# A recommender network on one core: one bag chunk moved behind the middle tile's last features, and idle matmuls before the last tile's last two chunks

### Which function is being tuned?

```python
pooled = emb_table[x].sum(axis=2)              # x: 512 x 26 x 8, table: 125000 x 64
feat = pooled.reshape(512, 1664)
for w1, b1, w2, b2 in layers:                  # hidden 1024, 1024, 512
    h = relu(feat @ w1 + b1)
    feat = relu(h @ w2 + b2 + feat)
return sigmoid(feat @ lin_w + lin_b)
```

### What was edited?

`REDUCED` for the pair of 32-row tiles loses one chunk: chunk 9 of the last tile is added after the middle tile's last features instead of ahead of them. In the first product of the last tile, three matmuls of the identity by 512 columns of a w2 that lies on chip are issued before chunk 11 and three before chunk 12. They write `acc[0]`, which that product of the last tile doesn't use (its sums are in `acc[2]` and `acc[3]`).

```diff
 REDUCED = {(128, 128): [0, 2, 2, 1], (128, 64): [0, 4, 4, 1], (64, 64): [0, 3, 2, 0], (64, 32): [0, 6, 4, 1],
-           (32, 32): [3, 4, 3, 0]}
+           (32, 32): [3, 4, 2, 0]}
...
+BUSY = {11: 3, 12: 3}
...
                 for i, (at, s) in enumerate(steps):
+                    if tile.last and p == 0 and s == 0:
+                        for _ in range(BUSY.get(at, 0)):
+                            nc.tensor.matmul(acc[0][:, :], ident, w2[1][:, 0, 0:512], start=True, stop=True)
                     if tile.late and p == 0 and s == 0 and at == tile.bag_units[0]:
                         multiply_last(ALL[t - 1])
```

### What did one profiled run look like?

One profiled execution on the slowest core, in us unless ns is written; L12 is line 12 of the kernel. 1 busy time (PEld: TensorE's weight loads), 2 busy tenths in 40 slices (PEclk: granted clock), 3 DMA queues, 4 the chain that ended last, 5 costly groups with the idle time before them and its releaser, 6 DMA issues.

```text
span 1072.2 us, 14565 instructions
## 1 busy us (share of the span) xinstructions
PE 571.0 (53%) x3845; PEld 322.5 (30%) x3845; DVE 128.8 (12%) x156; ACT 136.9 (13%) x420; POOL 774.0 (72%) x824
## 2 busy tenths in 40 slices
PE   0000304005999912102799960300599998998688
PEld 0000101002546501001345630100254654457455
DVE  0100101001012111010020220100101120111111
ACT  0000000000212300000121220000021232232312
POOL 6777777777777777777777777777777777777720
PEclk9999956556999965655899995655699999999979
DMA  9942311132262531311443613131236257779893
GB/s 360 392 120 28 105 29 27 27 105 75 76 213 74 176 106 29 106 28 31 121 142 98 222 28 106 27 107 27 72 99 203 59 201 255 249 272 344 306 348 130
DMA packets 66312, 148.13 MB, mean 138 GB/s; under 512 B 20327, under 2 KB 20470, under 8 KB 66230
## 3 DMA queue, kind: packets, MB, share of 16 engines
q1 hardware_dynamic: 36220, 103.09, 26.7%
q0 software_dynamic: 26240, 26.92, 12.4%
q10 hardware_dynamic: 3770, 17.19, 4.2%
HBM read 147.13 MB, written 0.00 MB: 137 GB/s over the span
## 4 chain that ended last, share of the span: by engine, by line
POOL 68%; issue 23%; PE 7%; DMA 1%; ACT 0%; DVE 0%; POOLq 0%; ACTq 0%
POOL rows L481 67%; PE acc L746 6%; POOL slot L481 1%; DMA rows<-table,idx_all 1%; PE turned L687 1%; PE acc L706 0%; DMA idx_all<-idx 0%; ACT by_batch L560 0%; DVE bags L507 0%; ACT hidden L568 0%; POOLq L327 0%; PE lin_ps L792 0%; PE turned L673 0%; DVE feat L515 0%; PE turned L695 0%
## 5 line engine op out<-in xcount | busy, mean ns | idle before, releaser
L481 POOL DMA_INDIRECT rows<-table,idx_all x808 | 762.5, 944 | 249.1 <-issue 244.9
L746 PE MATMUL acc<-slot,feat 128*32 128x128 f32 (+4 forms) x1404 | 251.2, 404 | 37.0 <-ACT feat L552 33.0
L746 PE MATMUL acc<-w_sb,hidden 128*128 128x416 f32 (+3 forms) x1280 | 241.0, 439 | 8.6 <-ACT hidden L573 5.2
L675 PE MATMUL turned<-consts,bags 128*128 128x128 f32 x39 | 10.5, 406 | 436.8 <-DVE bags L507 419.1
L746 PEld LDWEIGHTS acc<-slot,feat 128*32 128x32 f32 (+2 forms) x1404 | 132.2, 154 | 132.1 <-issue 81.2
L507 DVE TENSOR_REDUCE bags<-rows 128x128 f32<-128x1024 f32 (+2 forms) x75 | 90.8, 1228 | 536.4 <-DMA rows<-table,idx_all 536.4
L746 PEld LDWEIGHTS acc<-w_sb,hidden 128*32 128x32 f32 (+2 forms) x1280 | 118.9, 146 | 102.7 <-issue 79.0
L675 PEld LDWEIGHTS turned<-consts,bags 128*128 128x128 f32 x39 | 6.4, 198 | 444.7 <-DVE bags L507 329.5
L515 DVE TENSOR_TENSOR feat<-turned,feat 128x384 f32<-128x384 f32 (+4 forms) x72 | 31.8, 446 | 359.2 <-PE turned L687 326.0
L552 ACT ACTIVATE feat<-turned 128x512 f32<-128x512 f32 (+4 forms) x23 | 9.1, 398 | 453.3 <-PE turned L675 426.2
L560 ACT ACTIVATE by_batch<-acc 128x416 f32<-128x416 f32 (+4 forms) x88 | 39.5, 448 | 182.0 <-PE acc L746 180.1
(11 more groups left out here) (25 smaller groups left out, 79.6 us busy)
## 6 DMA issues: line engine op xcount, KB each, us to landing
slot<-w SPq DMA_DIRECT2D x138, 512.0 KB
slot<-table SPq DMA_DIRECT2D x960, 0.2 KB
slot<-w SPq DMA_DIRECT2D x58, 256.0 KB
w_sb<-w ACTq DMA_DIRECT2D x2, 6656.0 KB, 38.7
rows<-table,idx_all POOLq DMA_INDIRECT x808, 2.5
slot<-table ACTq DMA_DIRECT2D x576, 0.2 KB
rows<-w SPq DMA_DIRECT2D x14, 512.0 KB, 8.4
w_sb<-w ACTq DMA_DIRECT2D x1, 3328.0 KB, 60.2
```

The source lines that it names most:

```text
L481: nc.gpsimd.indirect_dma_start(place, None, table_d, bass.IndirectOffsetOnAxis(ap=idx_all[:, chunk.index + g:chunk.index + g + 1], axis=0) ...
L675: last = nc.tensor.transpose(out, bag, ident)
L746: last = nc.tensor.matmul(sum_of(tile, p, s)[j * m:(j + 1) * m, 0:blocks[s].width], source[:, k], weights[:, column:column + blocks[s].width],
```

### How long did it take before?

| | before |
|---|---|
| median of 3 runs | 1073.22 us (1072.53 to 1074.06) |
| profiled execution's time, its span | 1074.11 us, 1072.2 us |
| busy: PE, POOL, ACT, DVE | 53%, 72%, 13%, 12% |
| mean granted TensorE clock | 0.821 |
| chain that ended last: POOL, issue, PE, DMA | 68%, 23%, 7%, 1% |

### What did the forecast say?

The prediction took bag arrivals, set by GpSimd's gathers, to pace the last tile's first product, then TensorE's chain. Clock gain 3.1 less lateness 2.2 gave 0.9, or 2.7 at full clock; weighed, 1.5 us: 1071.7 us, range 1069.6 to 1074.3.

### Did it help?

About level: a run takes 0.25% more time than it did.

| | before | after |
|---|---|---|
| median of 13 runs each, same chip | 1073.87 us (1071.92 to 1074.93) | 1075.60 us (1073.98 to 1077.86) |
| ratio, 95% interval | | 1.0025 (1.0017 to 1.0033) |
| profiled execution's time, its span | 1074.11, 1072.2 us | 1074.94, 1073.0 us |
| mean granted TensorE clock | 0.821 | 0.825 |

By the ratio the kernel is slower by 0.25%, about 2.7 us; the medians of the table differ by 1.7 us, the means of the same runs by 2.5. The runs of after lie in two groups, seven from 1074.0 to 1075.6 us and six from 1076.7 to 1077.9 us; the profile is of the lower group. The runs of before spread over 3 us as well, and its profile (1074.11 us) is above their median, so the two spans alone (0.8 us apart) understate the loss.

What follows compares the result with a forecast made beforehand.

Steps and rivals of the forecast that it cites:

- The move of chunk 9 is worth nothing by itself: Before the middle tile's last features: removing a roughly 5 us stall gains about nothing, since GpSimd's gathers set the later wait.
- Lateness of 2.2 us: Last tile's first product: six idle products and chunk 11 end at 1034.5 us, 2.2 us after bag 12.
- Bag 11 a little later because weights are fetched earlier: Last tile's gathers: bags 11 and 12 still come at about 1025.7 and 1032.3 us, or a little later.
- The case that the prediction feared: Bag 11 2 us late, all six idle products at half clock (11.1 us), chunk 12 near 1040; end about 1078 us.
- A gain of 3.1 us from the clock: After the two waits, until about 1040.3 us: TensorE's work at 0.50 clock takes about 3.1 us less at full level.
- The two cases weighed against each other: Clock at the idle products' start: half gains 0.9 us, full gains 2.7; weighed about two to one for half.
- the full-clock case: Clock already full when the idle products start: the six end at 1032.7 us, gain 2.7; the less likely, about one to two.

### Why was the prediction wrong?

The prediction was 1071.7 us, a gain of 1.5; measured was 1075.6 us, a loss of 0.25% against the kernel before on the same chip. The main cause is that six idle products are more than the wait for bag 12 holds (bag 12 is the last tile's last chunk, 12, added up by VectorE, and bag 11 the one before): they keep TensorE busy for 4.7 us after bag 12 is ready, and three of them are pure delay. With only the three ahead of chunk 11 the kernel took 1072.85 us (ratio 1.0003), with only the three ahead of chunk 12 it took 1072.27 us (0.9989), and in the trace of each TensorE was at the upper clock afterwards; with all six it lost 0.25%. Each ratio is to the kernel before run beside it.

- **The move of chunk 9 is worth nothing by itself: right.** The move alone took 1073.64 us, ratio 1.0005 (0.9996 to 1.0014), although TensorE's stall of 6.11 us fell to 0.82. The end hangs on bag 12, whose gathers GpSimd issues one every 1.25 us with the chunk moved as without; the idle time went to the waits for bags 11 and 12.
- **Lateness of 2.2 us: mis-sized, measured 4.67 us.** This is the step that failed: with 4.67 the sum, 3.1 us of clock less 2.2 of lateness, turns from a gain of 0.9 into a loss of 1.6. The prediction started the six idle products at 1026.7 us, once bag 11 was in at 1025.7; they started at 1028.77. Bag 11 came at 1027.13 (+1.4 us), and turning it and multiplying chunk 10 took 1.6 us at the lower clock, from 1027.19 to 1028.77, instead of 1.0. From there the six and chunk 11 took 7.2 us, where the sum had 7.8. Bag 12 came 0.9 us earlier than in the first profile, mostly because its last gather began 0.7 us earlier, which added to the lateness. By the prediction's own sum the first three and chunk 11 would have been done at 1031.7 us, before bag 12 at 1032.3: all the lateness was the second three's, and what they would bring was not asked. (One reading under that sum was off too: in the kernel before, the clock rose nearer 5 than 4 us after TensorE resumed at 1018.61, as its mean of 0.62 from 1022 to 1024 us says.)
- **Bag 11 a little later because weights are fetched earlier: the direction right, the size not in the sum.** With the chunk moved, bag 11 was added 5.6 to 6.4 us after its last gather began, in five executions; with the chunk left in place 4.2 to 5.2 us, in three. (Each gather follows the one before by 1.25 us, so chunk 11's last begins 5.0 us before the last of all.) For bag 12 there is no such difference, 5.4 to 5.5 against 5.4 to 5.8 us. Whether the DMA queues are the reason stays open. The first two profiles would fit it (393 GB/s from 1024 to 1026 us in the changed kernel, 323 in the one before), but the other traces show 371 and 378 without the move and 374 to 389 with it. The case that the prediction feared, bag 11 2 us later, all six at the lower clock and 1078 us, came only in part: bag 11 was 1.4 us later, but the clock rose during the first three.
- **A gain of 3.1 us from the clock: right against the profile that it was read from, not against every execution.** From taking up bag 12 to the next features the changed kernel needed 1044.31 - 1036.01 = 8.30 us, against 11.33 in the first profile of the kernel before. But a second execution of that kernel, without any idle product, held the clock at 1.00 there and needed 8.41 us. One profile was taken for all executions, and it was one in which the clock fell. From taking up bag 12 to the end of the span the changed kernel needed 37.0 us, against 39.9 and 37.8 in the two executions of the kernel before: a gain of 2.9 us against the one, of 0.8 us against the other.
- **The two cases weighed against each other** (the clock low or full when the idle products begin) both came out on the gaining side because the gain was held fixed at 3.1 and the start at 1026.7 us. With the six idle products and without the move both blocks ran at the upper level, but they began at 1029.33, bag 12 was taken up 2.92 us late where the full-clock case had 0.4, and the kernel took 1074.60 us (ratio 1.0019).

Net, by the traces, from the end of bag 12's addition to the end of the span: 39.9 and 37.9 us in the kernel before, 41.7 and 42.8 with all six idle products, 38.5 with only those ahead of chunk 11, 39.3 with only those ahead of chunk 12. So six cost 1.7 to 4.9 us, depending on which executions are set against each other; measured was 2.7. Whole spans compare less well: the last gather began anywhere from 1025.39 to 1027.38 us in the eight traces (1025.53 and 1027.38 in the two kernels with three idle products), and that moves the end as well.

### What carries over to other kernels?

Filler that keeps an engine's clock up should end before the thing that the engine waits for arrives, or be late by less than the clock gives back. Count its length from the latest start and the slower clock, and stop at the smallest amount that brings the clock, since every filler instruction past that is delay at full price. Before paying for a gain that hangs on the clock, look at more than one execution: the fall of the clock that one profile shows may not be in the next. And a long stall taken out ahead of a wait that another engine sets moves the idle time, it doesn't shorten the kernel.

### What did the runs show of the hardware that was not expected?

The same program got a different clock in different executions: after bag 12 the kernel before ran at 0.50 for 6 us in one and at 1.00 throughout in another. Nor does a fall always come in the wait: in the first profile TensorE waited from 1029.7 to 1032.3 us at a granted 1.00 and fell to 0.50 near 1034, after it had resumed. In other traces it came in the wait: with the idle products ahead of chunk 11 alone TensorE waited 3.52 us for bag 11, until 1026.74, and the mean clock of 1024 to 1026 us is 0.71 already. The windows, two of the first profile and one of that trace:

```profile
1030.00:1032.00 2.00, 0.00 (x0) 0.00 (x0) 0.15 (x1) 0.00 (x0) 0.00 (x0) 1.00 1.00 397
...
1034.00:1036.00 2.00, 1.63 (x17) 0.62 (x17) 0.33 (x1) 0.45 (x2) 0.00 (x0) 0.50 1.02 414
```
```profile
1024.00:1026.00 2.00, 0.00 (x0) 0.00 (x0) 0.00 (x0) 0.00 (x0) 1.42 (x2) 0.71 1.02 382
```

The Trainium skill, on its page "TensorE: Matmul & The Clock Gate", section "What's actually happening", says that the point at which the clock changes varies from run to run, and that one kernel counted 6, 11 or 14 slow matmuls at its start. That is said of the rise at a kernel's start; what varied here, by 2.9 us over one product, was whether the clock fell in the middle of a kernel, after waits of 2.65 and 1.32 us. Three float32 products of 128 by 512 took 2.84 us at the upper level, and the next instruction began 2.68 us after the first of them, so 0.89 to 0.95 us each, in line with the estimate of 0.93.
